# Stationary operands with a step between their elements in an adjacency-weighted attention kernel

## The diff under test

The high and low parts of the probabilities are written so that the four query tiles are interleaved: element q of tile m lies at 4q + m of its ring buffer, and the weighted sum reads its 128 stationary columns with a step of 4 elements (16 bytes). U is written with two key tiles interleaved, and the scores read it with a step of 2 elements (8 bytes). The writers (two on ScalarE, two on VectorE) now write in steps, and the two on VectorE also read the high part in steps. Number and size of all instructions stay; the moving operands (hT, v) stay contiguous.

```diff
+        def by_query_tile(t, u):
+            return t[:, u % RING].rearrange("k (q m) -> k m q", m=TPH)
+        def query_tiles(t, u):
+            return t[:, u % RING].rearrange("k (m q) -> k m q", m=TPH)
+        def by_key_tile(t, c, half):
+            return t[:, c, half * BANK:(half + 1) * BANK].rearrange("d (y t) -> d t y", t=2)
+        def key_tiles(bank):
+            return work[:, bank].rearrange("d (t y) -> d t y", t=2)
...
-                    act.activation(uT_hi[:, c, half * BANK:(half + 1) * BANK], work[:, U_BANK[g]], ACT.Identity,
+                    act.activation(by_key_tile(uT_hi, c, half), key_tiles(U_BANK[g]), ACT.Identity,
                                    bias=a_col[:, c:c + 1]).then_inc(uT_hi_ready, 1)
...
-                    act.activation(pT_hi[:, u % RING], prob[:, u % RING], ACT.Copy).then_inc(pT_hi_ready, 1)
+                    act.activation(by_query_tile(pT_hi, u), query_tiles(prob, u), ACT.Copy).then_inc(pT_hi_ready, 1)
...
-                    dve.scalar_tensor_tensor(out=uT_lo[:, c, cols], in0=work[:, U_BANK[g]],
-                                             scalar=a_col[:, c:c + 1], in1=uT_hi[:, c, cols].bitcast(F32),
+                    dve.scalar_tensor_tensor(out=by_key_tile(uT_lo, c, half), in0=key_tiles(U_BANK[g]),
+                                             scalar=a_col[:, c:c + 1], in1=by_key_tile(uT_hi, c, half).bitcast(F32),
                                              op0=ALU.add, op1=ALU.subtract).then_inc(uT_lo_ready, 1)
...
-                    dve.tensor_tensor(pT_lo[:, u % RING], prob[:, u % RING], pT_hi[:, u % RING].bitcast(F32),
-                                      ALU.subtract).then_inc(pT_lo_ready, 1)
+                    dve.tensor_tensor(by_query_tile(pT_lo, u), query_tiles(prob, u),
+                                      by_query_tile(pT_hi, u).bitcast(F32), ALU.subtract).then_inc(pT_lo_ready, 1)
...
-                keys = slice(i * P, (i + 1) * P)
+                keys = slice(i % 2 * P, (i % 2 + 1) * P)
...
-                    last = product(work[:, u % 2], uT_hi[:, c, keys], uT_lo[:, c, keys],
+                    last = product(work[:, u % 2], by_key_tile(uT_hi, c, i // TPH)[:, i % TPH // 2, keys],
+                                   by_key_tile(uT_lo, c, i // TPH)[:, i % TPH // 2, keys],
                                    hT_hi[:, c, queries], hT_lo[:, c, queries], c == 0, c == CH - 1)
...
-                    last = product(o_ps[:, m], pT_hi[:, u % RING, m * P:(m + 1) * P],
-                                   pT_lo[:, u % RING, m * P:(m + 1) * P],
+                    last = product(o_ps[:, m], by_query_tile(pT_hi, u)[:, m], by_query_tile(pT_lo, u)[:, m],
                                    v_hi[:, i], v_lo[:, i], i == 0, i == TILES - 1)
```

More of the change, by code:

```diff
@@ L792, in graph @@
                     half, c = divmod(g, CH)
-                    cols = slice(half * BANK, (half + 1) * BANK)
-                    dve.scalar_tensor_tensor(out=uT_lo[:, c, cols], in0=work[:, U_BANK[g]],
-                                             scalar=a_col[:, c:c + 1], in1=uT_hi[:, c, cols].bitcast(F32),
+                    dve.scalar_tensor_tensor(out=by_key_tile(uT_lo, c, half), in0=key_tiles(U_BANK[g]),
+                                             scalar=a_col[:, c:c + 1], in1=by_key_tile(uT_hi, c, half).bitcast(F32),
                                              op0=ALU.add, op1=ALU.subtract).then_inc(uT_lo_ready, 1)
```

## The computation

```python
def layer(x, adj, Wq_w, Wq_b, Wk_w, Wk_b, Wv_w, Wv_b):
    query = einsum('bnd,od->bno', x, Wq_w) + Wq_b
    keyt = einsum('bnd,od->bno', x, Wk_w) + Wk_b
    value = einsum('bnd,od->bno', x, Wv_w) + Wv_b
    weight = einsum('bqd,bkd->bqk', query, keyt)
    weight = adj * exp(weight)
    weight = weight / sum(weight, axis=2, keepdims=True)
    return einsum('bqk,bkd->bqd', weight, value)

h = maximum(_layernorm(x, axis=-1), 0.0)
x = x + layer(h, adj, ...)
```

## Where the time went without the edit

| what | value |
|---|---|
| time, median of 3 (lowest to highest) | 2131.14 us (2131.11 to 2131.66) |
| profiled execution: time, span | 2130.22 us, 2128.4 us |
| TensorE matmul busy | 2117.0 us, 99%, 9311 instructions |
| TensorE weight load busy | 1748.9 us, 82%, 9311 instructions |
| VectorE busy | 1646.8 us, 77% |
| ScalarE busy | 784.5 us, 37% |
| GpSimd busy | 627.8 us, 29% |
| granted TensorE clock | 1.0 |

### One profiled run, no edit

The page is one execution under the profiler, slowest core; times in us unless marked ns, Lnnn a source line. Parts: engine busy times, 40 slices in busy tenths (PEclk is TensorE's granted clock), DMA queues, the critical chain, the costliest instruction groups (busy, mean ns, idle before and its releaser), DMA issues.

```text
span 2128.4 us, 29313 instructions
## 1 busy us (share of the span) xinstructions
PE 2117.0 (99%) x9311; PEld 1748.9 (82%) x9311; DVE 1646.8 (77%) x3791; ACT 784.5 (37%) x1420; POOL 627.8 (29%) x406
## 2 busy tenths in 40 slices
PE   8999999999999999999999999999999999999999
PEld 6888888888888888888888888888888888888887
DVE  7877787777878768788778877778777787777855
ACT  5242342523325243342433424334252342523321
POOL 3240423404243042431414214042240423304222
PEclk9999999999999999999999999999999999999999
DMA  6333223233232333233331333323333323233211
GB/s 163 65 94 80 66 94 79 79 79 85 80 72 79 93 85 88 51 89 89 84 94 40 103 75 99 79 58 100 66 92 79 69 89 79 79 79 90 69 40 60
DMA packets 214348, 172.08 MB, mean 81 GB/s; under 512 B 7400, under 2 KB 204016, under 8 KB 206192
## 3 DMA queue, kind: packets, MB, share of 16 engines
q1 hardware_dynamic: 213184, 170.69, 31.9%
q10 hardware_dynamic: 1072, 0.53, 0.1%
HBM read 137.63 MB, written 33.55 MB: 80 GB/s over the span
## 4 chain that ended last, share of the span: by engine, by line
PE 97%; DVE 1%; DMA 0%; SPq 0%; ACT 0%; issue 0%; DVEq 0%
PE work L907 22%; PE work L908 22%; PE work L909 22%; PE o_ps L907 11%; PE o_ps L908 11%; PE o_ps L909 11%; DMA xn<-in_x_dram 0%; DVE prob L717 0%; DVE xn L659 0%; DVE hT_lo L723 0%; SPq L246 0%; DVE stats L579 0%; DVE unused L670 0%; DVE res L776 0%; ACT hT_hi L453 0%
## 5 line engine op out<-in xcount | busy, mean ns | idle before, releaser
L809 DVE TENSOR_TENSOR prob<-e_sb,prob 128x512 f32<-128x512 f32 x256 | 223.2, 872 | 267.4 <-ACT e_sb L506 266.1
L907 PE MATMUL work<-hT_hi,uT_hi 128*128 128x512 f32 x1024 | 398.3, 389 | 0.0
L908 PE MATMUL work<-hT_lo,uT_hi 128*128 128x512 f32 x1024 | 398.3, 389 | 0.0
L909 PE MATMUL work<-hT_hi,uT_lo 128*128 128x512 f32 x1024 | 398.3, 389 | 0.0
L907 PE MATMUL o_ps<-v_hi,pT_hi 128*128 128x512 f32 x1024 | 398.3, 389 | 0.0
L908 PE MATMUL o_ps<-v_lo,pT_hi 128*128 128x512 f32 x1024 | 398.3, 389 | 0.0
L909 PE MATMUL o_ps<-v_hi,pT_lo 128*128 128x512 f32 x1024 | 398.3, 389 | 0.0
L375 POOL TENSOR_TENSOR prob_sum<-prob 128x512 f32<-128x512 f32 x32 | 41.5, 1298 | 1034.1 <-DVE prob L809 1034.1
L375 POOL TENSOR_TENSOR prob_sum<-prob_sum,prob 128x512 f32<-128x512 f32 x192 | 263.7, 1373 | 225.5 <-DVE prob L809 225.5
L506 ACT ACTIVATE e_sb<-work,s_col 128x512 f32<-128x512 f32 x256 | 175.6, 686 | 392.1 <-PE work L909 391.5
L747 DVE STREAM_TRANSPOSE prob<-adj_in 128x512 f32<-128x512 f32 x256 | 280.6, 1096 | 0.0
(11 more groups left out here) (97 smaller groups left out, 3045.6 us busy)
## 6 DMA issues: line engine op xcount, KB each, us to landing
adj_in<-in_adj_dram SPq DMA_DIRECT2D x256, 256.0 KB, 4.6
res<-in_x_dram SPq DMA_DIRECT2D x32, 1024.0 KB, 4.8
xn<-in_x_dram SPq DMA_DIRECT2D x126, 256.0 KB, 5.5
out_dram<-res SPq DMA_DIRECT2D x31, 1024.0 KB, 3.9
adj_in<-in_L_gnn_Wk_w_dram SPq DMA_DIRECT2D x4, 256.0 KB, 7.1
adj_in<-in_L_gnn_Wq_w_dram SPq DMA_DIRECT2D x4, 256.0 KB, 7.3
res<-in_L_gnn_Wv_w_dram SPq DMA_DIRECT2D x2, 512.0 KB, 8.0
out_dram<-res SPq DMA_DIRECT2D x4, 256.0 KB, 2.8
```

Of the source, the lines that this page charges most:

```text
L809: dve.tensor_tensor(prob[:, u % RING], e_sb[:, u % 2], prob[:, u % RING], ALU.mult).then_inc(prob_ready, 1)
L907: pe.matmul(out_ps, lhs_hi, rhs_hi, start=first, stop=False)
L908: pe.matmul(out_ps, lhs_hi, rhs_lo, start=False, stop=False)
L909: return pe.matmul(out_ps, lhs_lo, rhs_hi, start=False, stop=last)
```

## Expected

The prediction took TensorE to bound the kernel and added +123 us (weighted sum) and +41 us (scores), together +164 us, for about 2295 us, range 2128 to 2560 us; slower 72%, same 25%, faster 3%.

## Timing with the edit

The edit cost 2.2% of the run time.

The changed kernel takes 2177.48 us (2177.22 to 2177.98) against 2131.21 us of the kernel before timed beside it: ratio 1.0218, 95% interval 1.0206 to 1.0230, slower by 46.3 us. The profiled execution has a span of 2175.4 us at a granted clock of 1.0.

A forecast was written before the change was run, and what follows sets the result against it.

The forecast's parts named there:

- TensorE bounds the kernel and the reads decide: 97% of the chain that ended last is PE; the change steps the stationary reads of 6144 of 9311 matmuls.
- the writers cost nothing: ScalarE's and VectorE's stepped writes get slower but have 5.4 us per unit and three units' lead; nothing counted.
- a longer load record was coming: Stationary loads with a 16-byte step: 314 ns against 190 ns at start-up, longer than the 227 ns between matmuls.
- the term per matmul: Stepped stationary loads: +40 ns x 3072 = +123 us in the weighted sum, +13 ns x 3072 = +41 us in the scores.
- the prediction's law: An adjacent load's 14 ns stall grows with separate places read: twice for 8-byte steps, four times for 16-byte steps.
- the heavier branch: Next matmul waits for the whole longer load: 92 ns per weighted-sum matmul, some 30 ns per scores one; +380 us, 2510 us.
- strongest way to the other side: Stepped loads only get longer within the stream's 213 ns, so the kernel stays at 2131 us; "same" was given 25%.

## Afterwards

### Why the kernel got slower by 46 us and not by 164

**The main cause.** Both products read their stationary columns in steps, and with 512 moving columns TensorE then starts a matmul every 233.6 ns (scores, step of 2 elements, 8 bytes) and every 234.8 ns (weighted sum, step of 4 elements, 16 bytes) instead of every 226.7 ns. 3072 x 6.9 ns + 3072 x 8.1 ns = 46 us, all that was measured. With the stepped reads alone the kernel took 2178.0 us (ratio 1.0218, as the whole change); with the stepped writes alone 2130.9 us (ratio 0.9994). With the probabilities alone in steps, written and read, it took 28.4 us more than before; the other 18 us go with U.

**Right: TensorE bounds the kernel and the reads decide.** The prediction put everything on the stationary reads of 6144 matmuls. The chain that ended last is 97% PE before and after, and PE waits nowhere anew.

**Right: the writers cost nothing.** It was forecast that ScalarE and VectorE become slower and stay hidden. ScalarE's copy went from 633 to 1145 ns and VectorE's subtraction from 871 to 1209 ns, and the kernel with these stepped writes and adjacent reads was no slower at all.

**Right: a longer load record was coming.** From a start-up load in steps of 16 bytes (314 ns against 190 ns) the prediction expected loads longer than the distance between matmuls. The weighted sum's came to 310 ns.

**Wrong: the size of the term per matmul.** The prediction took the 14 ns that an adjacent pair of load and matmul lasts beyond its 213 ns of streaming for the price of the places the load reads, and multiplied it: +13 ns for a step of 2, +40 ns for a step of 4, together +164 us and 2295 us. Measured were 6.9 ns (+21 us instead of +41 us) and 8.1 ns (+25 us instead of +123 us). A kernel that read the same tensors in other steps showed no such growth: 233.3, 235 and 235.0 ns for steps of 2, 3 and 4 elements, where the prediction's law wants 240, 253 and 267 ns. Nor do the 14 ns belong to the places: in kernels that streamed 256 or 384 moving columns, with part of the work left out, a matmul took 13.3 ns beyond its streaming with adjacent loads and with a step of 2 alike (120.0 and 173.3 ns between starts). A number at one point is not a law.

**Wrong as well: the heavier branch.** It had the next matmul of the weighted sum wait for the whole load record (+92 ns each, 2510 us; the 10 ns that it adds to the record stand in no row that it names). A record of a load is longer than the time for which it holds up the next one. With only 128 moving columns, so that the loads set the pace, the starts came every 111 ns for adjacent columns (record 192 ns), 118 ns for a step of 2 (196 ns) and 233 ns for a step of 4 (329 ns; 310 ns beside 512 columns). So 78 to 96 ns of each record overlap with the next load.

**What the load does cost.** This least distance, the floor that the load sets, doesn't move with the stream: 233 ns for a step of 4 with 128, 256 and 384 moving columns, 240 ns for a step of 8 with 256 and 241 ns with 384. For a step of 3 it was seen at one width alone: 177 ns with 384, where adjacent columns took 173 ns. So a step of 16 bytes doubles the load (111 to 233 ns), and beside 512 columns the matmuls were 226.7 ns apart anyway, which hides nearly all of it. With 384 columns the same step costs 60 ns a matmul, with 256 columns 113 ns. The load does grow with its places, then, from a step of 2 on (118, 177 and 233 ns); what the prediction had wrong is that the stream would feel it. Nor is it TensorE's own pace that a stepped load keeps: where the granted clock was 0.50 (1.2 GHz) instead of 1.00, the adjacent load of 128 columns took 213 ns instead of 111, and the ones with steps of 4 and 8 236 and 240 ns, against 233 and 240 ns.

The Trainium skill, page "Advanced Engine Details and Errata", section "SBUF Cachelines", speaks of lines of 16 bytes, of which an access wants at least two hits to run at full speed. The loads here agree: two 4-byte elements a line (step 2) cost 118 ns against 111, one a line (step 4) costs 233 ns, and a step of 8 hardly more (240 ns). An estimate from these figures, if a tile begins on a line: 128 elements with steps of 2, 3 and 4 lie in 64, 96 and 128 lines, which is 1.84, 1.84 and 1.82 ns a line; at that price the 32 lines of an adjacent load would be 59 ns, so its 111 ns, which follow the clock, have another limit.

The Trainium skill, page "TensorE: Matmul & The Clock Gate", section "LDWEIGHTS (loading the stationary operand)", puts a load in ns at its columns divided by 1.2, which gives an estimate of 107 ns for 128. The floor of 111 ns for adjacent columns at a granted clock of 1.0 agrees; the record of 188 ns doesn't, nor do the 213 ns at 0.50 and the 233 ns of a step of 4.

**What stays open.** The scores' 6.7 to 6.9 ns aren't explained by such a floor, since a load with a step of 2 holds the next for 118 ns only, far below 227. It goes with the width of the stream: 6.7 ns with 512 moving columns, 0.0 ns with 384 and with 256, and with 448 the adjacent load was itself the slower one (206.7 ns against 203.5). A step of 3, whose load needs 177 ns, pays 8 ns with 512 columns too. So for the weighted sum the floor (233 ns, 6.7 above 226.7) or that other reason would do for most of the 8.1 ns, and they weren't taken apart. The floor alone isn't the whole account there: with 128 columns the starts of a step of 4 are a nearly even 232 to 236 ns apart, while in the changed kernel distances of 231, 240, 232 and 237 ns follow each other over and over, 235.0 ns on average. That the steps of ScalarE's and VectorE's writes aren't it is shown, and their traffic leaves no mark either: all 2864 distances inside the changed kernel's units of scores are 233 or 234 ns, whatever the other engines do beside them. How the two reads of TensorE, the stationary and the moving one, meet is not shown. The prediction's strongest way to the other side, a load that only grows inside the stream's time, is thus what nearly happened, less 7 to 8 ns.

### What to carry to other kernels

Keep stationary fp32r columns adjacent, or at most every second one, which cost 3% of a matmul with 512 moving columns and nothing with 256 or 384. A step of four elements makes the load of 128 columns last 233 ns instead of 111; 512 moving columns hide that but for 4% of a matmul, and fewer don't. Judge a load by the distance between two matmuls' starts in a stretch where loads set the pace, not by its record. Ask of an engine that is full what each instruction adds to the distance between two starts; writers that nearly double may be free beside it.

### What else the runs showed of the hardware

The distance of 226.7 ns is exact through all of the kernel before (226.67 ns in each stage), and the 384 and 256 wide ones came to 173.3 and 120.0 ns: each is 13.3 ns above columns divided by 2.4 per ns. With 448 columns it was 20 ns above for adjacent loads (206.7 ns), so the addition isn't the same for all widths.

The slower pace outlasts its cause. In the kernel with only the probabilities interleaved, the first scores after a weighted sum, whose own loads are adjacent, started 232 and 231 ns apart and then 226.7 ns. In the one with many steps, a weighted sum with adjacent loads behind scores with a step of 4 had 231, 236, 228, 233 and 231 ns, and only then 226.7 ns. The timeline of PE of the former from the first of such scores:

```profile
1025.29 0.40 PE L921 MATMUL work<-hT_hi,uT_hi 128*128 128x512 f32 x1
1025.53 0.39 PE L922 MATMUL work<-hT_lo,uT_hi 128*128 128x512 f32 x1
1025.76 0.39 PE L923 MATMUL work<-hT_hi,uT_lo 128*128 128x512 f32 x1
1025.98 0.39 PE L921 MATMUL work<-hT_hi,uT_hi 128*128 128x512 f32 x1
1026.21 0.39 PE L922 MATMUL work<-hT_lo,uT_hi 128*128 128x512 f32 x1
```

ScalarE's copy of 512 f32 elements to fp32r took 1131 to 1145 ns when it wrote in steps of 16 bytes against 633 ns, and 717 ns against 690 ns for U in steps of 8 bytes; VectorE's subtraction, reading and writing in steps of 16 bytes, 1209 to 1228 ns against 871 ns, and that of U in steps of 8 bytes 745 ns against 744 ns.
